# A graph layer on eight cores: x loaded in eight loads of two batches instead of sixteen of one

**Profiler page.** How to read it: one execution, slowest core, us unless ns; L and a number is a source line. 1 busy time by engine, 2 the same in 40 slices (tenths; PEclk the granted TensorE clock), 3 DMA queues, 4 the chain that set the end, 5 groups by cost and what they waited for, 6 DMA issues and landing times.

```text
span 224.4 us, 2563 instructions; the slowest of 8 cores (221.5 to 224.4 us)
## 1 busy us (share of the span) xinstructions
PE 152.6 (68%) x688; PEld 71.5 (32%) x688; DVE 157.8 (70%) x337; ACT 81.3 (36%) x149; POOL 36.5 (16%) x23
## 2 busy tenths in 40 slices
PE   0049999999999998997999799898769200000000
PEld 0013444444444443443444344343358100000000
DVE  0587887876868785687687878745777786797554
ACT  0366527436353470532415145050230000037780
POOL 1031230330430303123043030223000000000000
PEclk9999999999999999999999999999999955555555
DMA  6999999999999999999999999999999999899994
GB/s 192 280 313 353 336 336 360 335 333 345 334 344 348 324 332 318 336 342 329 348 343 345 342 328 358 336 340 340 342 328 330 337 351 337 269 299 320 332 344 112
DMA packets 14047, 72.77 MB, mean 324 GB/s; under 512 B 1489, under 2 KB 2642, under 8 KB 9938
## 3 DMA queue, kind: packets, MB, share of 16 engines
q1 hardware_dynamic: 13888, 72.36, 96.5%
q10 hardware_dynamic: 146, 0.26, 0.3%
HBM read 71.57 MB, written 1.05 MB: 324 GB/s over the span
## 4 chain that ended last, share of the span: by engine, by line
DMA 82%; DVE 6%; issue 5%; ACT 4%; SPq 2%; DVEq 0%; ACTq 0%
DMA adj_ring<-rows 45%; DMA adj_ring<-cols 31%; DMA h_parts<-cols 6%; ACT h_full L302 4%; DVE flags L425 2%; SPq L253 1%; SPq L240 1%; DVE mask L411 1%; DVE veps L388 1%; DVE shift L404 0%; DVE rstd L401 0%; DVE newt L399 0%; DVE newt L396 0%; DVE flags L530 0%; DVE x_own L453 0%
## 5 line engine op out<-in xcount | busy, mean ns | idle before, releaser
L561 PE MATMUL ps_z<-mask,h_parts 128*128 128x512 fp8e5 x512 | 117.3, 383 | 2.0 <-POOL h_parts L283 1.9
L561 PEld LDWEIGHTS ps_z<-mask,h_parts 128*128 128x128 f16 x512 | 50.2, 99 | 64.8 <-issue 6.3
L411 DVE TENSOR_SCALAR mask<-adj_ring 128x2048 uint8<-128x2048 f32 x32 | 45.3, 1416 | 23.3 <-DMA adj_ring<-rows 23.2
L425 DVE TENSOR_SCALAR_CACHE_REDUCE flags<-adj_ring 128x1792 uint8<-128x1792 f32 x24 | 48.5, 2020 | 16.2 <-DMA adj_ring<-cols 15.9
L283 POOL TENSOR_TENSOR h_parts<-h_full,h_parts 128x1024 f16<-128x1024 f32 x16 | 35.8, 2236 | 115.9 <-ACT h_parts L313 115.9
L550 PE MATMUL ps_count<-mask,ones 128*128 128x512 fp8e5 x128 | 33.7, 386 | 17.4 <-DVE mask L411 17.4
L302 ACT ACTIVATE h_full<-x_ring,shift,rstd 128x256 f32<-128x256 f32 x56 | 29.1, 589 | 25.4 <-DVE shift L404 25.4
L351 ACT ACTIVATE own_flags<-mask 128x896 bf16<-128x896 fp8e5 (+1 forms) x15 | 14.1, 939 | 39.5 <-DVE mask L465 37.2
L550 PEld LDWEIGHTS ps_count<-mask,ones 128*128 128x128 f16 x128 | 12.2, 98 | 33.7 <-issue 20.2
L292 ACT ACTIVATE root<-rvar 128x4 f32<-128x4 f32 x16 | 3.3, 205 | 47.7 <-DVE rvar L390 47.7
L378 DVE BATCH_NORM_STATS2 stats<-x_ring 128x6 f32<-128x256 f32 x56 | 19.6, 414 | 0.1
(11 more groups left out here) (32 smaller groups left out, 48.8 us busy)
## 6 DMA issues: line engine op xcount, KB each, us to landing
adj_ring<-rows SPq DMA_DIRECT2D x32, 1024.0 KB, 20.9
adj_ring<-cols SPq DMA_DIRECT2D x24, 896.0 KB, 18.8
x_ring<-x SPq DMA_DIRECT2D x14, 512.0 KB, 17.7
adj_ring<-cols SPq DMA_DIRECT2D x8, 448.0 KB, 6.9
h_parts<-cols SPq DMA_DIRECT2D x6, 448.0 KB, 6.8
x_own<-x SPq DMA_DIRECT2D x2, 512.0 KB, 5.5
out<-x_own SPq DMA_DIRECT2D x1, 768.0 KB, 7.4
h_parts<-cols SPq DMA_DIRECT2D x1, 384.0 KB, 6.1
```

The source lines that it names most:

```text
L411: nc.vector.tensor_scalar(mask[:, g:g + ROW_GROUPS, :].rearrange("p g r -> p (g r)"), adj_ring[:, n % SLOTS, 0:ROW_GROUPS * R], 0.0, float ...
L425: nc.vector.tensor_scalar(flags[:, i % 2, 0:length], adj_ring[:, n % SLOTS, 0:length], 0.0, None, ALU.not_equal, ALU.add, accum_out=deg_pa ...
L561: last = nc.tensor.matmul(ps_z[fh][ih][:, :], h_part[:, h_slot(g), fh * P:(fh + 1) * P], moving(g, ih), start=(g == 0 and h_part is h_hi), ...
```

**Starting point.**

| | before |
|---|---|
| time, median of 3 runs | 225.78 us (225.26 to 225.92) |
| the profiled execution's own time | 225.96 us |
| its span, slowest core | 224.4 us (cores 221.5 to 224.4) |
| PE busy | 152.6 us (68%) |
| DVE busy | 157.8 us (70%) |
| ACT busy | 81.3 us (36%) |
| DMA queue of the loads | 13888 packets, 72.36 MB, 96.5% of 16 engines' span |
| mean rate | 324 GB/s |
| chain that ended last | DMA 82%, DVE 6%, issue 5%, ACT 4%, SP's queue 2% |

**Computes.**

```python
def _layernorm(x, axis=-1, eps=1e-05):
    m = jnp.mean(x, axis=axis, keepdims=True)
    v = jnp.var(x, axis=axis, keepdims=True)
    return (x - m) / jnp.sqrt(v + eps)

# x (8192, 256) fp32; adj (8192, 8192) fp32 of zeros and ones, ones on the diagonal,
# elsewhere one with probability 0.00195; W (256, 256), b (256,) fp32
def reference(x, adj, L0_gnn_W, L0_gnn_b):
    def _L0_gnn_ref(input_features, adj, W, b):
        A = (adj != 0).astype(input_features.dtype)
        hidden = input_features @ W + b
        deg = jnp.sum(A, axis=0)
        return A @ hidden / deg[:, None]
    h = jnp.maximum(_layernorm(x, axis=-1), 0.0)
    x = x + _L0_gnn_ref(h, adj, L0_gnn_W, L0_gnn_b)
    return x
```

**Patch.** x is loaded two batches at a time: eight loads of 1 MB with 8 KB in a row for each partition, where there were sixteen of 512 KB with 4 KB. The ring has three slots of two batches, twice the room; z_sb and count_sb, which had room of their own, now lie where the ring's slots were. The first load brings both batches of the core's own rows, with one semaphore. A pair is issued ahead of the adj rows of every second batch, and it waits until both batches of the pair three before it are normalized.

```diff
--- before.py
+++ after.py
@@ -38,6 +38,7 @@
 ROW_CHUNKS = GROUPS // ROW_GROUPS
 TILES = R // P
 OWN_BATCHES = TILES // BATCH
+assert OWN_BATCHES == 2
 OTHERS = N - R
 BANK = 512
 IH = R // BANK
@@ -59,7 +60,8 @@
 WINDOW = 5
 
 ROW_PITCH = P * ROW_GROUPS * R + 9 * R
-X_PITCH = P * BATCH * F + 5 * R
+PAIR = 2
+X_PITCH = P * PAIR * BATCH * F + 5 * R
 
 X_SLOTS = 3
 SLOTS = 7
@@ -88,8 +90,8 @@
             first += length
     order = [("x", 0)]
     for b in range(BATCHES):
-        if b + 1 < BATCHES:
-            order.append(("x", b + 1))
+        if b % PAIR == 0 and b + PAIR < BATCHES:
+            order.append(("x", b // PAIR + 1))
         for c in range(BATCH // ROW_GROUPS):
             order.append(("row", b * (BATCH // ROW_GROUPS) + c))
         if b in DEG_AFTER:
@@ -99,7 +101,7 @@
 
 def build_program():
     nc = bass.Bass("TRN2", target_bir_lowering=False)
-    x = nc.dram_tensor("x", [BATCHES, X_PITCH], FP32, kind="ExternalInput").ap()
+    x = nc.dram_tensor("x", [BATCHES // PAIR, X_PITCH], FP32, kind="ExternalInput").ap()
     rows = nc.dram_tensor("rows", [ROW_CHUNKS, ROW_PITCH], FP32, kind="ExternalInput").ap()
     col_starts, col_size = cols_layout()
     cols = nc.dram_tensor("cols", [col_size], FP32, kind="ExternalInput").ap()
@@ -122,7 +124,7 @@
 
     with ctx:
         x_own = sb("x_own", [P, TILES, F], FP32)
-        x_ring = sb("x_ring", [P, X_SLOTS, BATCH, F], FP32)
+        x_ring = sb("x_ring", [P, X_SLOTS, PAIR * BATCH, F], FP32)
         adj_ring = sb("adj_ring", [P, SLOTS, SLOT], FP32)
         mask = sb("mask", [P, GROUPS, R], U8)
         h_full = sb("h_full", [P, 2, BATCH, F], FP32)
@@ -137,8 +139,9 @@
         w_sb = sb("w_sb", [P, FH, F], FP32)
         b_pad = sb("b_pad", [P, F], FP32)
         ones = sb("ones", [P, P], FP16)
-        z_sb = sb("z_sb", [P, FH, R], FP32)
-        count_sb = sb("count_sb", [P, R], FP32)
+        x_slots = x_ring[:, :, :, :].rearrange("p s g f -> p (s g f)")
+        z_sb = x_slots[:, 0:FH * R].rearrange("p (h r) -> p h r", h=FH)
+        count_sb = x_slots[:, FH * R:(FH + 1) * R]
         stats = sb("stats", [P, 2, BATCH, 6], FP32)
         mv = sb("mv", [P, GROUPS, 2], FP32)
         veps = sb("veps", [P, GROUPS], FP32)
@@ -161,7 +164,7 @@
         ps_y = ps_spare + ps_count
         assert len(ps_y) * (BANK // F) == TILES
 
-        s_x_own = [sem(f"x_own_loaded{n}") for n in range(OWN_BATCHES)]
+        s_x_own = sem("x_own_loaded")
         s_x = [sem(f"x_loaded{n}") for n in range(X_SLOTS)]
         s_adj = [sem(f"adj_loaded{n}") for n in range(SLOTS)]
         s_last = [sem(f"last_tile_loaded{k}") for k in range(len(LAST_PARTS))]
@@ -192,24 +195,27 @@
         def rows_from(chunk):
             return rows[chunk, 0:P * ROW_GROUPS * R].rearrange("(p r) -> p r", p=P)
 
-        def x_from(batch):
-            return x[batch, 0:P * BATCH * F].rearrange("(p g f) -> p g f", p=P, g=BATCH)
+        def x_from(pair):
+            return x[pair, 0:P * PAIR * BATCH * F].rearrange("(p g f) -> p g f", p=P, g=PAIR * BATCH)
 
         def cols_from(t, part):
             start = col_starts[t, part]
             return cols[start:start + P * DEG_PARTS[t][part]].rearrange("(p w) -> p w", p=P)
 
+        def x_pair_at(pair):
+            if pair == 0:
+                return x_own[:, :, :]
+            return x_ring[:, (pair - 1) % X_SLOTS, :, :]
+
+        def x_pair_loaded(pair):
+
+            if pair == 0:
+                return s_x_own, 16
+            return s_x[(pair - 1) % X_SLOTS], 16 * ((pair - 1) // X_SLOTS + 1)
+
         def x_at(batch):
-            if batch < OWN_BATCHES:
-                return x_own[:, batch * BATCH:(batch + 1) * BATCH, :]
-            return x_ring[:, (batch - OWN_BATCHES) % X_SLOTS, :, :]
-
-        def x_loaded(batch):
-
-            if batch < OWN_BATCHES:
-                return s_x_own[batch], 16
-            n = batch - OWN_BATCHES
-            return s_x[n % X_SLOTS], 16 * (n // X_SLOTS + 1)
+            first = batch % PAIR * BATCH
+            return x_pair_at(batch // PAIR)[:, first:first + BATCH, :]
 
         def adj_loaded(n):
             return s_adj[n % SLOTS], 16 * (n // SLOTS + 1)
@@ -233,12 +239,11 @@
             n = 0
             for load in order:
                 if load[0] == "x":
-                    batch = load[1]
-                    if batch >= OWN_BATCHES + X_SLOTS:
-
-                        sp.wait_ge(s_relu, batch - X_SLOTS + 1)
-                    sp.dma_start(x_at(batch), x_from(batch))\
-                      .then_inc(x_loaded(batch)[0], 16)
+                    pair = load[1]
+                    if pair > X_SLOTS:
+
+                        sp.wait_ge(s_relu, (pair - X_SLOTS + 1) * PAIR)
+                    sp.dma_start(x_pair_at(pair), x_from(pair)).then_inc(x_pair_loaded(pair)[0], 16)
                     continue
                 if n >= SLOTS:
 
@@ -373,7 +378,7 @@
                 dve.wait_ge(s_ln, ln_steps[0])
 
             def statistics(batch):
-                dve.wait_ge(*x_loaded(batch))
+                dve.wait_ge(*x_pair_loaded(batch // PAIR))
                 for i in range(BATCH):
                     last = nc.vector.bn_stats(stats[:, batch % 2, i, :], x_at(batch)[:, i, :])
                 last.then_inc(s_stats, 1)
@@ -594,8 +599,9 @@
 
             return np.concatenate([a[first:], a[:first]])
 
-        x_c = np.zeros((BATCHES, X_PITCH), np.float32)
-        x_c[:, :P * BATCH * F] = rolled(x).reshape(BATCHES, BATCH, P, F).transpose(0, 2, 1, 3).reshape(BATCHES, -1)
+        x_c = np.zeros((BATCHES // PAIR, X_PITCH), np.float32)
+        x_c[:, :P * PAIR * BATCH * F] = rolled(x).reshape(BATCHES // PAIR, PAIR * BATCH, P, F).transpose(0, 2, 1, 3)\
+            .reshape(BATCHES // PAIR, -1)
         rows_c = np.zeros((ROW_CHUNKS, ROW_PITCH), np.float32)
         rows_c[:, :P * ROW_GROUPS * R] = rolled(adj[first:end].T).reshape(ROW_CHUNKS, ROW_GROUPS, P, R)\
             .transpose(0, 2, 1, 3).reshape(ROW_CHUNKS, -1)
```

**Effect.** Change in run time: -0.29%.

The kernel after takes 225.71 us (median of 22 runs, 224.85 to 226.81), the kernel before, timed beside it, 226.32 us (22 runs, 225.22 to 227.06). The ratio is 0.9971, 95% interval 0.9958 to 0.9984: faster by about 0.3%, or 0.66 us. The profiled execution after took 225.99 us; its span is 224.4 us, the same as that of the one before, so the gain can't be read off a single span.

A forecast was written before the change was run, and what follows sets the result against it. The prediction took the DMA transfers to bound the kernel, with no byte added or removed. From 225.8 us it subtracted 0.6 us for longer x runs, counting nothing else, for about 225.2 us, range 223.8 to 226.7.

The forecast's parts named there:

- The stream sets the end: Whole kernel: transfers set the end, DMA share 1.00 from 28 to 190 us; time changes only through rate or a gap.
- Run length: Stretch in which x is loaded: runs growing from 4 to 8 KB lift 338 to 340 GB/s, 0.6 us less.
- The sum: Whole kernel: 225.8 us minus 0.6 us gives about 225.2 us.
- the tail's 326 GB/s: Tail, with 3.5 KB runs and windows holding loads back: its rate means run length alone can't be worth much.
- The looser waits: SyncE's 79.1 us of waits for x slots: loosening them removes nothing from the stream, as the queue is never empty.
- The later start: Start: first statistics half a megabyte later, first mask a whole megabyte, about 3 us, later; not on the path.
- The strongest objection: First megabyte's delay holds VectorE back, adjacency slots come free 3 us later, the stream gets that gap; end at 228.8 us.
- the two chances: Whole kernel's time: within 0.3% of the kernel before 0.43, faster 0.36; slower had 0.21.

**Why the prediction was right.**

**The main cause.** The kernel is faster by 0.29% (0.16 to 0.42%), from 226.32 to 225.71 us, because x is cut into 1024 pieces fewer (a piece is one contiguous run that a load moves for one partition) in a stream of transfers that is full for nearly all of the time. With x loaded in the same eight loads of 1 MB, the same order and the same ring, but in runs of 4 KB, the kernel took 226.52 us against 226.30 of the kernel before (ratio 1.0014, 0.9998 to 1.0031): the gain was gone.

**The stream sets the end.** The prediction took the time to be that of the transfers, changed only by their rate or by a gap. The profile after bears it out: the DMA share, the mean busy share of the core's 16 DMA engines, is 1.00 from 28 to 190 us.

**Run length was the only term, 0.6 us, and measured 0.66 us** (226.3 us x 0.0029). The prediction let the longer runs of x, 8 KB instead of 4, raise the rate. The term came from 338 GB/s with x in the stream and 340 without, on one core. That basis was thin: on the same core the row after reads 337 and 340. The mean of the eight cores goes from 337.6 to 338.5 GB/s, which accounts for 0.3 us. The mechanism was right; that the size came so close is partly luck. The sum, 225.2 us, was 0.5 us low because it started from 225.78 us, the median of three runs, where 22 runs gave 226.32. What holds the term up is the runs in which the effect is larger:

| the kernel after, with | pieces more | us more than after | ns for each piece |
|---|---|---|---|
| x in 4 KB runs | 1024 | 226.3 x (1.0014 - 0.9971) = 0.97 | 0.95 |
| adj rows in 4 KB runs | 4096 | 226.3 x (1.0100 - 0.9971) = 2.92 | 0.71 |
| x in 1 KB runs | 7168 | 226.3 x (1.0279 - 0.9971) = 6.97 | 0.97 |
| x scattered into 1 KB places | 6272 | 226.3 x (1.0118 - 0.9971) = 3.33 | 0.53 |

The change's own 0.66 us over 1024 pieces is 0.64 ns. So a piece cost 0.5 to 1.0 ns of the kernel's time, 8 to 16 ns of one of the 16 engines; by the intervals, what is measured for 1024 pieces is uncertain by about half of its size.

The loss of rate alone gives a narrower figure. From 28 to 194 us the mean rate of the eight cores is 338.2 GB/s in the kernel after, 334.8 with adj rows in 4 KB runs, 332.1 with x in 1 KB runs and 331.4 with x scattered. Over these 166 us that is 1.7, 3.0 and 3.3 us, for about 3480, 4940 and 4730 packets more in that time as the mean of the eight cores: 0.5 to 0.7 ns for each. With x scattered this is the whole loss. With rows in 4 KB and x in 1 KB runs part of the loss isn't in the rate: from 194 to 206 us the DMA share falls to 0.95 and 0.83, as the mean of the eight cores, against 0.98 after and 0.99 with x scattered, and with x in 1 KB runs the start is slower too. What opens this gap is not shown.

The Trainium skill gives a smaller figure: its page "DMA: Bandwidth & Descriptors", section "Why small descriptors are slow (HBM only)", has a fixed overhead of about 3 cycles for each packet; if these are cycles of the 850 MHz fabric that it states under "Specifications", this is an estimate of 3.5 ns on one engine, or 0.2 us for 1024 pieces over 16 engines. The direction agrees; the measured size is two to five times that, and the measurement decides. The table under "Specifications" on that page of the Trainium skill puts the size from which transfers run at line rate at 512 B. Here pieces of 1 KB lowered the rate of the x stretch from 338.5 to 329 GB/s, so between 1 KB and 8 KB the size still counted.

The prediction called the tail's 326 GB/s with runs of 3.5 KB a sign that run length is worth little. It is little, but that row couldn't show it: windows hold loads back there, and the stretch isn't comparable.

**The looser waits brought no measured gain.** The prediction set aside 79.1 us of waits for x slots because the queue was never empty. The kernel before with twice the slots, and z and counts in the ring's place, took 226.08 us against 226.30 (ratio as recorded 1.0000, 0.9987 to 1.0012, so at most 0.13% faster); the waits only moved, to 147.0 us for adj slots instead of 144.3 us in all.

**The later start isn't on the path.** The prediction put the first mask about 3 us later, without effect. On the slowest core the first mask came 2.55 us later (14.49 instead of 11.94 us), and the last matmul 3.0 us later (177.26 instead of 174.26 us). The flags that need the mask's room were made only from 199.85 us, so 22 us of slack took it up; as the mean of the eight cores these flags came at 199.0 instead of 199.2 us, no later than before. The strongest objection, a gap of 3 us in the stream through late adj slots, did not occur: 337 GB/s and a DMA share of 1.00 from 28 to 131 us, and from 190 to 206 us a mean share of the eight cores of 0.98 before and after.

**Range and chances.** 225.71 us lies inside 223.8 to 226.7. The gain sits on the border between no change and faster by over 0.3%, as the two chances (0.43 and 0.36) had it.

What stays open: which part of the transfer path a piece costs time in, why 1 KB runs in memory cost more than 1 KB places on arrival, and whether x's place in memory has a share in the 0.66 us. The run with 4 KB runs put that place back too; the kernel with x scattered on arrival left it alone and still lost 3.33 us, so pieces cost time without it.

**What to carry to other kernels.**

Here the queue of transfers was full and its share 1.00 from 28 to 190 us, waits of the issuing engine were no measurable cost, and more buffers bought no measurable gain; in such a kernel, count the pieces instead. Here a piece cost 0.5 to 1 ns of the kernel's time, so halving the pieces of a small operand (8.4 of 72 MB) bought 0.3%, and halving the runs of the large one (33.6 MB) lost 1.3% against the kernel after. A tile that is interleaved where it arrives cuts the transfer as well: eight places of 1 KB for each partition cost 1.5% though memory was read in runs of 8 KB.

**What the runs showed of the hardware that was not expected.**

A load cut into many pieces holds up the engine that issues the next one. SyncE's issue of a row load (shortest, median, longest in ns) in the kernel after, and with x in 1 KB runs:

```profile
L258 SPq DMA_DIRECT2D adj_ring<-rows x32: 327/328/1212, 2.0 to 132.2; - x32
```

```profile
L261 SPq DMA_DIRECT2D adj_ring<-rows x32: 327/1068/15557, 2.2 to 139.6; - x32
```

The longest issue grew from 1.2 to 15.6 us, and the chain of that kernel runs through SyncE's queue for 43% of its span. Meanwhile the DMA share stayed at 1.00 from 28 to 131 us, so on that stretch the stalled issue reads as the sign of a full queue and not as the loss itself; no run separates the two.
